# Quantised feed-forward: transposing fp32 rows that carry the rounding constant, and the order of VectorE's passes around them

**Profile.** The page is one execution under the profiler, slowest core; times in us unless marked ns, Lnnn a source line. Parts: engine busy times, 40 slices in busy tenths (PEclk is TensorE's granted clock), DMA queues, the critical chain, the costliest instruction groups (busy, mean ns, idle before and its releaser), DMA issues. The chain is left out here.

```text
span 2238.9 us, 61113 instructions
## 1 busy us (share of the span) xinstructions
PE 1872.2 (84%) x21583; PEld 1381.5 (62%) x21586; DVE 1380.7 (62%) x3371; ACT 1013.1 (45%) x2025; POOL 1017.8 (45%) x1079
## 2 busy tenths in 40 slices
PE   7999979996666748885799859999999999985664
PEld 4767758885655636664577636666676666752332
DVE  4777746774454544333366546777677776754998
ACT  2555534441101103332467525555555555543997
POOL 1333322222454453223788335565655656542443
PEclk8999979997787769988799969999999999996766
DMA  6311128981111119663444010101101011000111
GB/s 194 91 37 35 35 78 300 328 300 53 32 35 33 34 45 289 210 212 96 144 136 130 20 51 28 36 30 31 36 24 36 27 34 36 16 13 25 54 59 45
DMA packets 157256, 192.98 MB, mean 86 GB/s; under 512 B 27997, under 2 KB 140768, under 8 KB 157167
## 3 DMA queue, kind: packets, MB, share of 16 engines
q1 hardware_dynamic: 146785, 188.58, 26.7%
q0 software_dynamic: 10272, 2.62, 0.6%
q10 hardware_dynamic: 110, 0.61, 0.1%
HBM read 140.91 MB, written 77.51 MB: 98 GB/s over the span
## 5 line engine op out<-in xcount | busy, mean ns | idle before, releaser
L3034 DVE TENSOR_REDUCE xa_kq<-xa_A 100x4 f32<-100x1444 f32 x128 | 212.7, 1661 | 158.3 <-PE xa_A L2702 158.3
L2861 ACT ACTIVATE xa_prob<-xa_A 121x1600 f32<-121x1600 f32 x96 | 144.5, 1505 | 234.1 <-PE xa_A L2729 234.1
L2940 POOL TENSOR_TENSOR xa_prob<-xa_prob,xa_exp_bias 121x1600 f32<-121x1600 f32 x64 | 228.8, 3575 | 41.1 <-ACT xa_prob L2861 41.0
L1439 POOL DMA_INDIRECT slot_rows<-rt_x_again,rt_slot_u x150 | 149.6, 998 | 168.5 <-DVE rt_x_again L1557 106.3
L1677 POOL DMA_INDIRECT contrib<-ex_y,ex_place_u x64 | 66.6, 1041 | 150.9 <-ACT ex_y L1729 133.1
L2965 POOL TENSOR_TENSOR xa_o_rstd<-xa_o_var,xa_power 100x1 f32<-100x1 f32 x32 | 17.8, 557 | 240.3 <-DVE xa_o_var L3074 240.3
L2729 PEld LDWEIGHTS xa_A<-xa_q2T,xa_kqT 17*121 17x121 f32 x3072 | 92.3, 184 | 46.7 <-issue 29.5
L2702 PE MATMUL xa_A<-xa_kqT 16*100 16x361 f32 x1024 | 112.6, 509 | 6.8 <-ACT xa_prob L2861 6.8
L2729 PE MATMUL xa_A<-xa_q2T,xa_kqT 17*121 17x100 f32 x3072 | 108.5, 278 | 4.8 <-DVE xa_kq L3034 4.2
L1359 PEld LDWEIGHTS rt_H<-rt_xT,rt_ws 128*88 128x88 f32 x800 | 106.0, 179 | 4.5 <-issue 2.4
L1359 PE MATMUL rt_H<-rt_xT,rt_ws 128*88 128x128 f32 x800 | 106.6, 299 | 0.4 <-issue 0.4
(11 more groups left out here) (355 smaller groups left out, 5079.5 us busy)
## 6 DMA issues: line engine op xcount, KB each, us to landing
ex_w<-in_w13T SPq DMA_DIRECT2D x64, 352.0 KB
contrib<-xs_zero SPq DMA_DIRECT2D x30, 640.0 KB
la_rows<-contrib SPq DMA_DIRECT2D x15, 1200.0 KB
xs_ctxT<-in_ctxT SPq DMA_DIRECT2D x32, 512.0 KB
xa_rows_t<-in_ctx SPq DMA_DIRECT2D x96, 121.0 KB
ex_w<-in_w2T SPq DMA_DIRECT2D x64, 176.0 KB
slot_rows<-xs_zero SPq DMA_DIRECT2D x32, 272.0 KB
ex_x_t<-slot_rows SPq DMA_DIRECT2D x64, 136.0 KB, 2.3
```

The source lines that it names most:

```text
L1439: nc.gpsimd.indirect_dma_start(slot_rows, bass.IndirectOffsetOnAxis(slot_u[:, k, n:n + 1], 0), x_again[:, k, :], None, bounds_check=SLOTS ...
L2861: nc.scalar.activation(prob[:, n, :].rearrange("p (h a) -> p h a", h=HPG), A[:ROWS, :, 0:G * T], ACT.Exp, scale=EXP_SCALE).then_inc(exp_re ...
L2940: nc.gpsimd.tensor_tensor(chunk, chunk, exp_bias[:, n, :].unsqueeze(1).to_broadcast([ROWS, HEADS, T]), ALU.mult).then_inc(biased, 1)
L3034: nc.vector.tensor_reduce(kq[:T, k, NCH, 4 * j:4 * j + 4, DH:DH + 1].rearrange("p h o -> p (h o)"), A[:T, :, 0:src_len], axis=AXIS_X, op=A ...
```

**Old kernel.**

- time, median of 3 runs: 2240.16 us (2238.82 to 2240.44)
- the profiled execution: 2240.6 us, its span 2238.9 us
- busy share of the span: PE 84%, DVE 62%, ACT 45%, POOL 45%
- feed-forward stage, us 2100 to 2140: DVE busy 37.99, ACT 36.66, PE 24.38, POOL 19.72 of 40; granted clock 0.76
- the same, us 2140 to 2180: DVE 37.99, ACT 36.09, PE 24.91, POOL 16.94 of 40; granted clock 0.63
- h passes of VectorE, mean of one: norm 1285 ns, max 1214, scale 745, rounding 688
- x passes of VectorE: norm 479 ns, max 409, scale 348, rounding 286
- other passes of VectorE: residual 484 ns, finish 405, statistics 421
- copies out of PSUM on ScalarE: h 1018 ns, x 376

**Computes.**

```python
def rmsnorm(x, w):
    v = jnp.mean(jnp.square(x.astype(jnp.float32)), axis=-1, keepdims=True)
    x_hat = x * jax.lax.rsqrt(v + EPS_NORM)
    return (x_hat * w).astype(x.dtype)

def activation_quant(x):
    scale = 127.0 / jnp.clip(jnp.max(jnp.abs(x), axis=-1, keepdims=True), EPS_Q, None)
    return jnp.clip(jnp.round(x * scale), -128, 127) / scale

def bitlinear(x, norm_w, w):
    x_norm = rmsnorm(x, norm_w)
    x_q = x_norm + jax.lax.stop_gradient(activation_quant(x_norm) - x_norm)
    w_q = w + jax.lax.stop_gradient(weight_quant(w) - w)
    return jnp.einsum('bsd,hd->bsh', x_q, w_q)
...
# h = bitlinear(x, norm1_w, w1)     256 -> 1024; relu, square, scale and bias
# y = bitlinear(h, norm2_w, w2)    1024 -> 256
# out = layernorm(x + y)
```

**Patch.**

- VectorE no longer subtracts the constant from the scaled rows. The scaled fp32 rows, constant included, are transposed against the fp32 identity, and the constant goes when the transposes are copied out of PSUM: for h on ScalarE, by a bias of -12582912.0, for x on VectorE, by the old subtract-and-clip. ScalarE's x copy is gone.
- The x copy stands on VectorE behind the next period's norm of h.
- The scaled rows have two buffers each. The transposes are fp32 in PSUM, twice as large, and the down product has one PSUM buffer instead of two, so it waits for the residual of the tile before.
- VectorE's order: scales and the two scaling passes come ahead of finish and residual.
- VectorE's periods are all written out by the new function `straight`; the other engines keep their loop of two.

```diff
-        identb = s.sb("identb", [P, P], BF16)
+        minus_round = s.sb("minus_round", [P, 1])
...
-        xn = s.sb("xn", [P, D])
-        xi = s.sb("xi", [P, D], BF16)
+        xn = s.sb("xn", [P, 2, D])
...
-        hn = s.sb("hn", [P, F])
-        hi = s.sb("hi", [P, F], BF16)
+        hn = s.sb("hn", [P, 2, F])
...
-        TT = s.ps("TT", [P, FC, P], BF16)
-        TX = s.ps("TX", [P, F], BF16)
-        Y = [s.ps(f"Y{k}", [P, 512]) for k in range(2)]
+        TT = s.ps("TT", [P, FC, P])
+        TX = s.ps("TX", [P, 512])
+        Y = s.ps("Y", [P, 512])
...
             @block.tensor
                 def turn_x(b):
-                    pe.wait_ge(xi_ready, at(b, 1, 1))
+                    k = b[1] % 2
+                    pe.wait_ge(x_scaled, at(b, 1, 1))
                     pe.wait_ge(xiT_ready, at(b, 1, 0))
                     for c in range(KC):
-                        last = nc.tensor.transpose(TX[:, c * P:(c + 1) * P], xi[:, c * P:(c + 1) * P], identb[:])
+                        last = nc.tensor.transpose(TX[:, c * P:(c + 1) * P], xn[:, k, c * P:(c + 1) * P], ident[:])
                     last.then_inc(x_turned, 1)
...
                 def turn_h(b):
-                    pe.wait_ge(hi_ready, at(b, 1, 1))
+                    k = b[1] % 2
+                    pe.wait_ge(h_scaled, at(b, 1, 1))
                     pe.wait_ge(hiT_ready, at(b, 1, 0))
                     for c in range(FC):
-                        last = nc.tensor.transpose(TT[:, c, :], hi[:, c * P:(c + 1) * P], identb[:])
+                        last = nc.tensor.transpose(TT[:, c, :], hn[:, k, c * P:(c + 1) * P], ident[:])
                     last.then_inc(h_turned, 1)
 
                 def down(b):
-                    k = b[1] % 2
                     pe.wait_ge(hiT_ready, at(b, 1, 1))
-                    pe.wait_ge(r_ready, at(later(b, -2), 1, 1))
+                    pe.wait_ge(r_ready, at(b, 1, 0))
                     for c in range(FC):
-                        last = nc.tensor.matmul(Y[k][:, 0:D], hiT[:, c, :], w2t[:, c, :], start=(c == 0), stop=(c == FC - 1))
+                        last = nc.tensor.matmul(Y[:, 0:D], hiT[:, c, :], w2t[:, c, :], start=(c == 0), stop=(c == FC - 1))
                     last.then_inc(y_done, 1)
...
             @block.scalar
-                def copy_x(b):
-                    act.wait_ge(x_turned, at(b, 1, 1))
-                    act.wait_ge(h_done, at(b, 1, 0))
-                    nc.scalar.activation(xiT[:].rearrange("p c t -> p (c t)"), TX[:, 0:KC * P], ACT.Copy).then_inc(xiT_ready, 1)
...
                 def copy_h(b):
                     act.wait_ge(h_turned, at(b, 1, 1))
                     act.wait_ge(y_done, at(b, 1, 0))
-                    nc.scalar.activation(hiT[:].rearrange("p c t -> p (c t)"), TT[:].rearrange("p c t -> p (c t)"), ACT.Copy).then_inc(hiT_ready, 1)
+                    nc.scalar.activation(hiT[:].rearrange("p c t -> p (c t)"), TT[:].rearrange("p c t -> p (c t)"), ACT.Identity,
+                                         bias=minus_round[:, 0:1]).then_inc(hiT_ready, 1)
...
-                    if has(3):
-                        copy_x(later(b, 3))
...
             @block.vector
                 def norm_h(b, slot):
...
-                    dve.wait_ge(hi_ready, at(b, 1, 0))
-                    nc.vector.scalar_tensor_tensor(hn[:], h[:, k, :], rms[:, slot, 0:1], n2[:], ALU.mult, ALU.mult).then_inc(hn_ready, 1)
+                    dve.wait_ge(h_turned, at(b, 1, -1))
+                    nc.vector.scalar_tensor_tensor(hn[:, k, :], h[:, k, :], rms[:, slot, 0:1], n2[:], ALU.mult, ALU.mult).then_inc(hn_ready, 1)
...
-                def whole_h(b):
-                    dve.wait_ge(h_scaled, at(b, 1, 1))
-                    dve.wait_ge(h_turned, at(b, 1, 0))
-                    nc.vector.tensor_scalar(hi[:], hn[:], ROUND, 127.0, ALU.subtract, ALU.min).then_inc(hi_ready, 1)
-
-                def whole_x(b):
-                    dve.wait_ge(x_scaled, at(b, 1, 1))
-                    dve.wait_ge(x_turned, at(b, 1, 0))
-                    nc.vector.tensor_scalar(xi[:], xn[:], ROUND, 127.0, ALU.subtract, ALU.min).then_inc(xi_ready, 1)
+                def copy_x(b):
+                    dve.wait_ge(x_turned, at(b, 1, 1))
+                    dve.wait_ge(h_done, at(b, 1, 0))
+                    nc.vector.tensor_scalar(xiT[:].rearrange("p c t -> p (c t)"), TX[:, 0:KC * P], ROUND, 127.0, ALU.subtract, ALU.min).then_inc(xiT_ready, 1)
...
                     if has(0):
                         norm_h(b, other)
+                    if has(2) and b[1] >= 1:
+                        copy_x(later(b, 2))
                     if has(3):
                         norm_x(later(b, 3), other)
                     if has(0):
                         max_h(b)
                     if has(3):
                         max_x(later(b, 3))
-                    if has(-2):
-                        finish(later(b, -2))
                     if has(0) or has(3):
                         scales(b, has)
-                    if has(-1):
-                        residual(later(b, -1), other)
                     if has(0):
                         scale_h(b)
                     if has(3):
                         scale_x(later(b, 3))
-                    if has(0):
-                        whole_h(b)
-                    if has(3):
-                        whole_x(later(b, 3))
+                    if has(-2):
+                        finish(later(b, -2))
+                    if has(-1):
+                        residual(later(b, -1), other)
                     if has(-1):
                         moments(later(b, -1))
-
-                periods(dve, NT, FIRST, LAST, REACH, body)
+                    if has(3) and b[1] < 0:
+                        copy_x(later(b, 3))
+
+                straight(NT, FIRST, LAST, body)
...
+def straight(NB, first, last, body):
+
+    for off in range(first, NB + last):
+        body((0, off), lambda d: 0 <= off + d < NB)
```

More of the change, by code:

```diff
@@ L3178, in bit_ffn @@
         xn_ready, hn_ready, x_max, h_max, scale_ready = (s.sem(n) for n in ("xn_ready", "hn_ready", "x_max", "h_max", "scale_ready"))
-        x_scaled, h_scaled, xi_ready, hi_ready = (s.sem(n) for n in ("x_scaled", "h_scaled", "xi_ready", "hi_ready"))
+        x_scaled, h_scaled = (s.sem(n) for n in ("x_scaled", "h_scaled"))
         x_turned, xiT_ready, h_done = (s.sem(n) for n in ("x_turned", "xiT_ready", "h_done"))
@@ L3335, in _ @@
             def _(act):
-                for sem in (x_squared, relu_done, h_squared, h_summed, h_ready, xiT_ready, hiT_ready):
+                for sem in (x_squared, relu_done, h_squared, h_summed, h_ready, hiT_ready):
                     act.sem_inc(sem, LEAD)
@@ L3401, in _ @@
             def _(dve):
-                for sem in (xn_ready, hn_ready, x_max, h_max, x_scaled, h_scaled, xi_ready, hi_ready, r_ready, o_stats_ready, o_mv_ready, out_ready):
+                for sem in (xn_ready, hn_ready, x_max, h_max, x_scaled, h_scaled, xiT_ready, r_ready, o_stats_ready, o_mv_ready, out_ready):
                     dve.sem_inc(sem, LEAD)
@@ L3405, in _ @@
                     dve.sem_inc(sem, LEAD - 3)
-                nc.vector.tensor_copy(identb[:], ident[:]).then_inc(const_ready, 1)
+                nc.vector.memset(minus_round[:], -ROUND).then_inc(const_ready, 1)
                 nc.vector.tensor_scalar(a_root[:], a_s[:], 1.0 / F ** 0.5, None, ALU.mult).then_inc(const_ready, 1)
@@ L3419, in norm_x @@
                     dve.wait_ge(rms_ready, at(later(b, -4), 1, 1))
-                    dve.wait_ge(xi_ready, at(b, 1, 0))
-                    nc.vector.scalar_tensor_tensor(xn[:], x_t[:, k, :], rms[:, slot, 1:2], n1[:], ALU.mult, ALU.mult).then_inc(xn_ready, 1)
+                    dve.wait_ge(x_turned, at(b, 1, -1))
+                    nc.vector.scalar_tensor_tensor(xn[:, k, :], x_t[:, k, :], rms[:, slot, 1:2], n1[:], ALU.mult, ALU.mult).then_inc(xn_ready, 1)
                 def max_h(b):
+                    k = b[1] % 2
                     dve.wait_ge(hn_ready, at(b, 1, 1))
-                    nc.vector.tensor_reduce(amax[:, 0:1], hn[:], axis=AXIS_X, op=ALU.max, apply_absolute_value=True).then_inc(h_max, 1)
+                    nc.vector.tensor_reduce(amax[:, 0:1], hn[:, k, :], axis=AXIS_X, op=ALU.max, apply_absolute_value=True).then_inc(h_max, 1)
                 def max_x(b):
+                    k = b[1] % 2
                     dve.wait_ge(xn_ready, at(b, 1, 1))
-                    nc.vector.tensor_reduce(amax[:, 1:2], xn[:], axis=AXIS_X, op=ALU.max, apply_absolute_value=True).then_inc(x_max, 1)
+                    nc.vector.tensor_reduce(amax[:, 1:2], xn[:, k, :], axis=AXIS_X, op=ALU.max, apply_absolute_value=True).then_inc(x_max, 1)
                 def scales(b, has):
@@ L3448, in scale_h @@
                 def scale_h(b):
+                    k = b[1] % 2
                     dve.wait_ge(scale_ready, at(b, 1, 1))
```

(19 more changed lines are left out.)

**Predicted.** The cross-engine loop over two tiles was taken to bind: 13.5 - 1.1 - 0.16 + 0.5 = 12.8 us, 6.4 per tile. Over about 22 tiles 8 us, less a quarter, 6.5 us: 2233.7 us, between 2226.5 and 2240.5.

**Effect.** Change in run time: -0.39%.

| | before | changed |
|---|---|---|
| time, median of 11 runs each | 2237.93 us (2231.14 to 2243.79) | 2229.74 us (2221.34 to 2238.62) |
| ratio, 95% interval | | 0.9961 (0.9944 to 0.9978) |
| span of the profiled execution | 2238.9 us | 2228.0 us |
| stage: first norm of x to the end of the last finish | 181.7 us | 175.7 us |
| one tile, mean of 15 in the steady part | 6.76 us | 6.53 us |

The kernel is 8.2 us faster, 0.39% by the ratio of the runs (4.9 to 12.5 us by its interval). Single runs of one kernel lie up to 17 us apart. So from here on the stage and its tiles are read from the traces: 6.0 us of the 10.9 between the two spans lie in the stage.

A forecast was written before the change was run, and what follows sets the result against it.

The forecast's parts named there:

- a quarter was taken off for the clock and the drain: Last stage, about 22 steady tiles: 8 us of gain cut by a quarter for clock and drain, to 6.5 us.
- The loop through the engines binds the kernel before, at 13.53 us for two tiles: Quantised feed-forward: the cross-engine loop over two tiles is tighter than VectorE alone, 6.77 against about 6.5 us per tile.
- VectorE's sum falls from 6.5 to about 6.2 us: VectorE in the last stage: two roundings go, one 0.42 us copy comes; its sum stays not much behind the engines' loop.
- 0.15 for all waits: VectorE's stretch of the engines' loop: passes that now wait for their forerunner add 0.15 us.
- The engines' loop falls to 12.8 us for two tiles: Cross-engine loop of the last stage: 13.5 - 1.1 - 0.16 + 0.5 = 12.8 us, 6.4 per tile.
- VectorE's part: Stretch of the engines' loop from the norm of h, now ending with the scaling: 5.76 us falls to 4.66 us.
- TensorE's chain at the low clock: Rival in the last stage: transposes, copy out and two products make 7.0 us per tile, kernel 2245 us; slower overall 0.11.

**Why the prediction was right, and where its steps missed.**

The time was forecast at 2233.7 us, 6.5 us or 0.29% below 2240.2; measured were 8.2 us or 0.39%, from 2237.9 to 2229.7. The direction held, and so did the size, in part by luck. The working gave 6.4 us per tile in place of 6.77, some 8 us, and a quarter was taken off for the clock and the drain. The steady tiles came down to 6.53 us only, held there by VectorE and not by the loop through the engines, and the stage became 6.0 us shorter. And a part of the change that the working gave no value, writing out VectorE's periods, turned out to be needed for any gain.

**The main cause.** The stage had two limits within 0.06 us per tile of each other, and the change lowers both. The first is VectorE in its hardware loop: tiles of 6.53 and 7.00 us in turn, 13.52 us for two. The second is the loop through the engines that spans two tiles: VectorE's passes over h, TensorE's transposes, ScalarE's copy out and its passes over a later tile, GpSimd's root, the next norm. It takes 13.40 us for two, as measured with VectorE written out. Writing VectorE's periods out alone left the second limit: 6.73 us per tile instead of 6.76, and no gain in the stage (181.6 us, before 181.7). All the rest of the change, with VectorE still in its loop, left the first: 6.80 us per tile, stage 180.9. Both together gave 6.53 us per tile and a stage of 175.7 us.

**"The loop through the engines binds the kernel before, at 13.53 us for two tiles": wrong by a little, and read from a row that does not show it.** This loop is the limit just behind; the one that ended last is VectorE with the turn of its hardware loop. The row of the norm of h says that 0.46 us of idle time ended with GpSimd's root. But the root had ended before the norm began:

```profile
2103.45 0.70 POOL L3264 TENSOR_TENSOR bf_rms<-bf_ms,bf_power 128x2 f32<-128x2 f32 x1 [0.16 <-POOL bf_ms L3258]
...
2103.84 0.06 DVE L3479 MEMSET bf_spare<- 128x1 f32 x1
...
2104.46 1.28 DVE L3414 SCALAR_TENSOR_TENSOR bf_hn<-bf_h,bf_rms,bf_n 128x1024 f32<-128x1024 f32 x1 [0.46 <-POOL bf_rms L3264]
```

This is the timeline of the kernel before. The root is there at 2104.15, and the norm starts 0.31 us later; with a true wait, in the kernel whose VectorE was written out alone, 0.09 us lay between. At other turns of the kernel before 0.10 to 0.31 us lie between. That distance alone proves little, since with only the transposes, the x copy and the missing roundings of the change put in, and the loop kept, 0.30 us lay there at turns at which the norm had waited. The proof is the distance to the norm from the memset, the short pass that ends VectorE's period. It is 0.61 or 0.62 us at every turn of the kernel before from us 2100 to 2190, whenever the root came, and just as long in the kernel before with the new order alone, where the root had been there for 1.7 us. Inside the body of both it is 0.17 us, and 0.08 us where VectorE is written out. So the loop takes 0.54 + 0.09 = 0.63 us of two tiles, and 2 x 6.44 + 0.63 = 13.51 us is what was measured. That the gap comes in every second tile, and the loop body holds two, was the sign. The prediction took the writing out for nothing; it is worth 6.80 - 6.53 = 0.27 us per tile in the changed kernel.

**"VectorE's sum falls from 6.5 to about 6.2 us", and so lies below the other limit: wrong, it stayed at 6.53 and became the limit.** Written out, the old passes took 6.44 us. Two roundings went, 0.80 us from start to start, and the x copy came, 0.34 us. The new order gave the rest back, because passes now follow directly on the pass whose result they need. VectorE in the changed kernel:

```profile
2140.02 0.41 DVE L3424 TENSOR_REDUCE bf_amax<-bf_xn 128x1 f32<-128x256 f32 x1
2140.52 0.17 DVE L3433 TENSOR_SCALAR bf_back<-bf_amax 128x2 f32<-128x2 f32 x1
...
2141.86 0.41 DVE L3441 TENSOR_SCALAR bf_x_o<-bf_r,bf_o_mv,bf_o_rstd 128x256 f32<-128x256 f32 x1
2142.40 0.49 DVE L3464 SCALAR_TENSOR_TENSOR bf_r<-bf_Y,bf_backw,bf_x_res 128x256 f32<-128x256 f32 x1
2142.92 0.43 DVE L3468 BATCH_NORM_STATS2 bf_o_stats<-bf_r 128x6 f32<-128x256 f32 x1
```

Scales behind the maximum of x start 0.50 us after it, where finish started after 0.32 in the kernel before. The residual, which overwrites what finish reads, starts 0.54 us after finish, where the scales started after 0.32. The statistics start 0.52 us after the residual, where the h scaling started after 0.40. That is 0.18 + 0.22 + 0.12 = 0.52 us, where the prediction had 0.15 for all waits. With finish and residual put back in their old places the passes took 5.97 us (6.44 - 0.80 + 0.34 = 5.98), so the order as a whole cost 0.56 us. The new order put into the kernel before, with nothing else, raised VectorE's sum from 6.52 to 7.09 us. Moving only finish back ahead of the scales in the changed kernel brought most tiles to 6.12 to 6.19 us, the mean to 6.34 and the stage to 172.3 us.

The Trainium skill ("VectorE: DVE Perf Modes", section "The DRAIN you can't avoid") reports a chain of copies on which a semaphore after each costs nothing extra. Here waiting on it does cost: a pass that needs nothing of its forerunner starts some 0.08 us before that one ends, and one that waits for it starts 0.03 to 0.13 us after the end. The same section says that a next instruction that is not held starts earlier, and with that the trace agrees.

**"The engines' loop falls to 12.8 us for two tiles": it fell, and its terms came, but it no longer decided the time.** In the changed kernel the root was there up to 0.8 us before it was needed, so this loop is shorter than VectorE's 13.05 us. With finish and residual in their old places it was the bound, at 6.51 us per tile or 13.02 for two, with a stretch of VectorE that is 0.51 us longer; that puts it at about 12.5 us here, by an estimate. Its terms, with the forecast in brackets: VectorE's part 4.71 us (4.66), the x copy 0.417 us (0.42), 0.09 us more for ScalarE's fp32 copy (0.1). From the end of the scaling to the end of the eight transposes it took 1.15 to 2.1 us (1.1 to 1.9 for the transposes). So the new order neither gained nor lost anything in the end: 6.53 us per tile with it and 6.51 without. It took 0.5 us off the engines' loop and put as much on VectorE.

**TensorE's chain at the low clock, which the prediction had as its way to 7.0 us per tile, did not come.** Granted clock and busy time, kernel before, then changed kernel, us 2090 to 2190 of each (us, PE, PEld, DVE, ACT and POOL busy, granted clock, DMA share, GB/s):

```profile
2090.00:2190.00 100.00, 62.56 (x327) 32.47 (x324) 94.64 (x222) 91.50 (x134) 45.26 (x74) 0.70 0.18 56
```

```profile
2090.00:2190.00 100.00, 66.02 (x340) 41.19 (x338) 94.19 (x216) 91.78 (x122) 45.13 (x78) 0.79 0.20 61
```

The granted clock, a mean of stretches at 2.4 and at 1.2 GHz, rose from 0.70 to 0.79 while TensorE's busy share rose from 63% to 66%. The dearer fp32 transposes, 21.8 us busy for 128 of them in us 2085 to 2190 against 10.5 us for 120 in bf16, cost the changed kernel nothing: TensorE had the idle time, and VectorE set the pace.

**What to carry to other kernels.**

Where idle time comes at the same place once per turn of a hardware loop, look when the named releaser ended before believing the name. If the idle time is equally long whenever the releaser ended, the turn is the limit, and writing out the busiest engine's periods removes it. Add up each limit with all else held, since a change may have to lower two of them to gain anything. On a full engine, put a pass that needs nothing between a pass and the one that reads its result, as long as it doesn't lengthen the chain through the other engines by more.

**What the runs showed of the hardware.**

- The turn of VectorE's hardware loop put 0.56 us between two passes of which neither waited for anything (0.64 us from start to start against 0.08 us inside the body), in the changed kernel with the loop put back; in the kernel before with the new order alone it was 0.45 us (0.62 against 0.17). The Trainium skill ("Advanced Engine Details and Errata", section "Control Flow Timing") gives about 108 ns for a compare-and-branch; the turn of 0.56 us, with whatever else it holds, took five times that.
- Waiting for the pass just before cost VectorE 0.12 to 0.22 us over a pass that needs nothing of it, for passes of 0.4 to 0.5 us.
- Eight fp32 transposes of 128x128 took 1.09 us where the granted clock was 1.00 and 1.97 us where it was 0.50 (changed kernel, us 2141.8 and 2148.3), against 0.62 and 1.03 us in bf16 at the same two levels, 2.4 and 1.2 GHz.
